# One comparison per chunk of 14 one-hots in the histogram of a graph layer

## The edit

A copy of the coarse ids of the columns is kept as f16. The 14 `tensor_scalar` comparisons of a chunk, each of 125 ids with one column's f32 value as its scalar, become one `tensor_tensor` comparison of 14 x 125 elements: the 125 ids repeated 14 times, with the 14 column values each repeated 125 times. Homes, waits between engines and signals stay as they were. TensorE's program is not touched.

```diff
+            coarse_h = tmp("coarse_h", [P, COLS], F16)
...
-            V.tensor_copy(coarse_ids[:], bucket_i[:]).then_inc(s_plan, 1)
+            V.tensor_copy(coarse_ids[:], bucket_i[:])
+            V.tensor_copy(coarse_h[:], coarse[:, 0:COLS]).then_inc(s_plan, 1)
             dve.wait_ge(s_plan, 17)
-            for c in range(COLS):
-                if c % CHUNK == 0 and c >= HOMES * CHUNK:
-                    dve.wait_ge(s_count_mm, c // CHUNK - HOMES + 1)
-                last = V.tensor_scalar(is_coarse[c // CHUNK % HOMES][:, c % CHUNK, :], coarse_ids[:], coarse[:, c:c + 1], None,
-                                       ALU.is_equal)
-                if c % CHUNK == CHUNK - 1:
-                    last.then_inc(s_is_coarse, 1)
+            for k in range(COLS // CHUNK):
+                if k >= HOMES:
+                    dve.wait_ge(s_count_mm, k - HOMES + 1)
+                V.tensor_tensor(is_coarse[k % HOMES], coarse_ids[:].unsqueeze(1).to_broadcast([P, CHUNK, COARSES]),
+                                coarse_h[:, k * CHUNK:(k + 1) * CHUNK].unsqueeze(2).to_broadcast([P, CHUNK, COARSES]),
+                                ALU.is_equal).then_inc(s_is_coarse, 1)
```

## What the kernel has to compute

```python
x = normal(50000, 128); src, dst = randint(50000), randint(50000)   # edges sorted by dst
edge_input = concatenate([x[row], x[col], edge_attr], axis=-1)      # row = src, col = dst
h = silu(edge_input @ eW1 + eb1)
m_ij = silu(h @ eW2 + eb2)
agg = segment_sum(m_ij, row, num_segments=50000)
update = silu(concatenate([x, agg], axis=-1) @ nW1 + nb1) @ nW2 + nb2
out = layernorm(x + (x + update))
```

## Where the time went without the edit

| what | us |
|---|---|
| median of 3 runs | 1602.62 (1601.33 to 1607.79) |
| span of the profiled execution | 1611.9 |
| TensorE matmuls busy | 1213.7 (75%) |
| GpSimd busy | 1023.1 (63%) |
| VectorE busy | 780.3 (48%) |
| ScalarE busy | 458.8 (28%) |
| first one-hot of the histogram starts at | 20.95 |
| write of `before_tile` starts at | 160.75 |
| first matmul on a group's windows starts at | 171.76 |

### One profiled run, no edit

One profiled execution on the slowest core, in us unless ns is written; L12 is line 12 of the kernel. 1 busy time (PEld: TensorE's weight loads), 2 busy tenths in 40 slices (PEclk: granted clock), 3 DMA queues, 4 the chain that ended last, 5 costly groups with the idle time before them and its releaser, 6 DMA issues.

```text
span 1611.9 us, 24482 instructions
## 1 busy us (share of the span) xinstructions
PE 1213.7 (75%) x6825; PEld 873.1 (54%) x6825; DVE 780.3 (48%) x3182; ACT 458.8 (28%) x846; POOL 1023.1 (63%) x1267
## 2 busy tenths in 40 slices
PE   1224487778788787888878887877877869999995
PEld 1224255545455454555555544544545559888884
DVE  7448434433443434434344333333333439888885
ACT  0000111122222222222222221211222227777775
POOL 7471745555556565555555665666666548998996
PEclk9999888999999999999988997998999979999998
DMA  9991443456666566565555655654655349999994
GB/s 379 413 413 40 134 151 119 135 159 191 186 186 198 176 189 190 178 191 182 182 183 178 181 177 155 183 179 142 195 168 166 90 138 399 411 413 412 411 406 180
DMA packets 175501, 352.97 MB, mean 219 GB/s; under 512 B 30350, under 2 KB 81855, under 8 KB 175364
## 3 DMA queue, kind: packets, MB, share of 16 engines
q1 hardware_dynamic: 128740, 230.97, 43.4%
q10 hardware_dynamic: 21600, 68.32, 10.6%
q0 software_dynamic: 25024, 52.10, 10.2%
HBM read 235.21 MB, written 116.06 MB: 218 GB/s over the span
## 4 chain that ended last, share of the span: by engine, by line
PE 41%; another core or an unknown queue 19%; issue 15%; DVE 7%; POOL 6%; ACTq 6%; DMA 3%; ACT 1%; POOLq 0%; SPq 0%; DVEq 0%
PE psum L658 11%; ACTq L763 6%; PE psum L702 5%; PE psum L681 4%; PE psum L732 4%; PE psum L704 4%; PE psum L689 3%; DMA ring<-table 3%; PE psum L700 3%; PE psum L714 3%; PE psum L646 3%; POOL windows L613 2%; PE psum L747 2%; DVE same L993 2%
## 5 line engine op out<-in xcount | busy, mean ns | idle before, releaser
L539 POOL DMA_INDIRECT table<-qs,pos x391 | 387.8, 992 | 361.6 <-DVE qs L1021 262.5
L496 POOL DMA_INDIRECT ring<-x_d,idx_src x391 | 380.5, 973 | 169.9 <-issue 117.8
L658 PE MATMUL psum<-work,windows 128*128 128x128 f32 x1568 | 241.6, 319 | 173.3 <-issue 164.7
L658 PEld LDWEIGHTS psum<-work,windows 128*128 128x128 f32 x1568 | 228.6, 229 | 244.3 <-issue 244.3
L977 DVE COPY work<-psum 128x512 f32<-128x512 f32 x98 | 67.8, 691 | 471.4 <-remote 300.1
L732 PE MATMUL psum<-work,ring 128*128 128x80 f32 x1250 | 157.5, 280 | 26.6 <-DVE work L1041 22.4
L732 PEld LDWEIGHTS psum<-work,ring 128*128 128x128 f32 x1250 | 149.6, 196 | 35.4 <-issue 22.7
L1021 DVE COPY qs<-psum 128x512 f32<-128x512 f32 x98 | 67.6, 690 | 188.2 <-remote 174.9
L681 PE MATMUL psum<-xT_in,w_self 128*128 128x320 f32 x314 | 128.7, 495 | 24.4 <-issue 19.6
L784 ACT COPY u_out<-psum 128x320 f32<-128x320 f32 x129 | 54.9, 426 | 290.4 <-remote 242.5
L773 ACT COPY work<-psum 128x512 f32<-128x512 f32 x98 | 57.4, 586 | 277.2 <-PE psum L658 194.3
(11 more groups left out here) (120 smaller groups left out, 1572.0 us busy)
## 6 DMA issues: line engine op xcount, KB each, us to landing
windows<-x_d SPq DMA_DIRECT2D x392, 128.0 KB
ring<-table SPq DMA_DIRECT2D x79, 528.0 KB, 10.6
table<-empty ACTq DMA_DIRECT2D x9, 4224.0 KB
edge_rows<-edges_dram SPq DMA_DIRECT2D x98, 384.0 KB
xT_in<-xT_d SPq DMA_DIRECT2D x78, 320.0 KB
out<-windows ACTq DMA_DIRECT2D x78, 320.0 KB, 6.1
u_dram<-u_out SPq DMA_DIRECT2D x64, 320.0 KB
own_x<-x_d SPq DMA_DIRECT2D x48, 320.0 KB, 8.3
```

The lines of the kernel that those rows point to most:

```text
L496: pool.indirect_dma_start(rows, None, x[:, :], bass.IndirectOffsetOnAxis(ap=idx[:, g * TILES + t:g * TILES + t + 1], axis=0)).then_inc(don ...
L539: pool.indirect_dma_start(table[:, :], bass.IndirectOffsetOnAxis(ap=pos[:, g * TILES + t:g * TILES + t + 1], axis=0), q[g % Q][:, t, :], None,
L658: last = nc.tensor.matmul(p_dst[:, t * P:(t + 1) * P], window[g % WINDOWS][:, t, r * D:(r + 1) * D], pick[g % 2][:, r, t * P:(t + 1) * P], ...
```

## Expected

The prediction took the setup before the loop as the bound, both engines waiting for instructions in slow stretches. Savings of 11.6 us on the histogram and about 3.5 on scans gave 1,602.6 - 15 = 1,588 us, range 1,579 to 1,599.

## Timing with the edit

New time over old: 0.9845, so faster.

| | before | after |
|---|---|---|
| median, us | 1602.13 (1601.33 to 1607.79, 4 runs) | 1577.96 (1574.37 to 1579.48, 4 runs) |
| ratio | | 0.9845, 95% interval 0.9816 to 0.9875 |
| span of the profiled execution | 1611.9 | 1572.9 |

The kernel is 24.2 us faster, 1.55%, clear of the interval. The two profiled spans differ by more, 39.0 us: the profiled execution of before was longer than any of its four timed ones (highest 1607.79), that of after is the shortest of four.

The account below looks back on a forecast made before the run.

Parts of the forecast that it names:

- the histogram end 11.6 us earlier: Setup before the loop: in the last quick stretch, 7.7 chunks at 1.66 us take 12.8 us, not 24.4, saving 11.6 us.
- The slow stretches would stay on TensorE: Setup, 41 to 69 and 91 to 131 us: TensorE keeps 392 matmuls and waits for instructions, so stays nearly as slow.
- Long comparisons hold up the gathers: Setup: gathers delayed up to 2 us each, slow stretches grow by more than is saved, 1,606 us; chance of slower 0.05.
- VectorE done well before 131 us, then 1.66 us per chunk on TensorE: Setup: VectorE runs ahead into the 18 homes; TensorE's chunks then take 1.66 us in place of 2.29.
- The size of a comparison: Setup, VectorE: one comparison of 1,750 elements takes about 2.1 us, at the rate of the 904-wide one, 1,101 ns.
- Scans of three banks move ahead of the last matmul and save 3.5 us: End of setup: scans of three banks, 4.72 us behind the last matmul, move ahead of it, about 3.5 us more saved.
- All that the groups wait for moves with the histogram: From setup into the loop over groups: everything the groups wait for moves by the same saving, 1,602.6 - 15 = 1,588 us.

## Looking back

### Why the prediction was right in direction and wrong in size and mechanism

The forecast was 1,588 us, range 1,579 to 1,599, faster with a chance of 0.80. Measured were 1577.96 us against 1602.13: faster, by 24.2 us where some 15 were forecast, just below the range. The forecast had the histogram end 11.6 us earlier, with its slow stretches kept, put 3.5 us of scans on top, and had all else move with it. The histogram ended 79.2 us earlier, the slow stretches in it vanished, and the time followed GpSimd's gathers. That a sum of other terms came within 10 us is chance.

**The main cause.** GpSimd gathers the source rows of the first 28 groups with 112 indirect transfers, one after the other, and only then scatters group 0's messages; the rest of the kernel follows that first scatter. Before, GpSimd stood still for 47.7 us in its two pauses for the histogram. After, it doesn't stand still for it at all, because the histogram is done at 76.4 us in place of 155.6. The bill for the start of the 112th gather, 200.5 us before and 175.6 after: 47.7 us of pauses less, 28 gathers 1.59 us long in place of 0.95 (28 x 0.64 = 17.9 us more), one further wait of 9.2 us in place of 4.0 (5.2 more), in sum 24.6 of the 24.9 us. The first scatter moved by 29.3 us, from 210.7 to 181.4. The other 4.4 us lie behind the 112th gather, where GpSimd waits for group 0's messages: in six of the seven kernels run the scatter came 4.7 to 10.2 us after that gather, 1.5 us after the copy of these messages.

From the first scatter to the last group's copy the seven kernels took 1,076 to 1,095 us. That spread of 19 us is nearly as large as the gain, so the first scatter sets the time only to within it. The test: in the kernel after, GpSimd was stopped for 39.8 us until group 0's messages were ready. The histogram still ended at 77 us and the messages were copied at 126 us in place of 180, but the first scatter came at 207.2 us, right behind the last gather, and the kernel took 1618.1 us in one run, slower than before beside it (1606.7).

**The slow stretches would stay on TensorE.** This is the step that failed. In the kernel before, TensorE ran only 14 matmuls from 41 to 69 us and 33 from 91 to 131 us, and the forecast kept these stretches nearly as slow, because both engines wait for instructions there and TensorE keeps its 392 matmuls. The stretches vanished (209 matmuls from 41 to 69 us), and the number of comparisons is not the reason: with all 392 short comparisons kept and the gathers set 1.89 us apart in place of 1.25, the same 28 us saw 148 matmuls in place of 14, and the kernel took 1587.8 us, ratio 0.9891, where the change has 0.9845. The other way round, with the comparison cut into three so that gathers follow each other at 1.30 to 1.44 us again, TensorE got one instruction per 0.7 us and the histogram ended at 135.2 us. It is no loading of instructions either: from 41 to 69 us of the kernel before, the DMA's queues moved this and no instruction packet:

```profile
q10 hardware_dynamic: 2438, 10.10, 89.2%
q0 software_dynamic: 708, 1.44, 13.3%
```

The Trainium skill's page "Runtime: NRT & Kernel Launch", section "Instruction fetch mechanics", says that instructions come in blocks of 16 KiB and that their loading is mostly hidden; the trace agrees on the block in one of its two instruction queues (56 packets with 0.92 MB, 16.4 KB each; the other's 81 packets have 0.66 MB, 8.1 KB each), and neither queue has a packet in this stretch.

**Long comparisons hold up the gathers.** The forecast named this, but as the way to a slower kernel (1,606 us). It happened: a gather starts every 1.89 us, the pitch of the comparisons, in place of 1.25. It cost GpSimd 17.9 us and was what freed the other engines. The Trainium skill's page "SBUF — State Buffer", section "Who interferes with whom", says that a VectorE instruction with two inputs in SBUF contends with a GpSimd instruction that reads SBUF; the gathers' 1.59 us beside comparisons and 0.95 us right behind them agree with that. The same section reports a probe in which `tensor_tensor`, the instruction of these comparisons, did not stall transfers of this kind; here each gather took 0.64 us longer beside it, and the measurement decides.

**VectorE done well before 131 us, then 1.66 us per chunk on TensorE.** VectorE was done at 74.6 us, but never ran ahead of TensorE, whose chunks came 1.89 us apart, 1.66 of work and 0.24 of waiting for the comparison. The size of a comparison was right, 1.976 us against about 2.1.

**Scans of three banks move ahead of the last matmul and save 3.5 us.** They did not, since VectorE and TensorE ended together: the last scans lie behind the last matmul as before, 4.72 us of them.

**All that the groups wait for moves with the histogram.** Wrong. The histogram ended 79.2 us earlier, the first matmuls on a group's windows came 70 us earlier (101.9 in place of 171.8), but group 0's messages only 29.3. In between GpSimd was still gathering every 1.25 us, and the engines got little done: 46 matmuls from 100 to 125 us, 8 from 125 to 150, none from 150 to 172. They moved again at 171.5 us, 9 us after the 108th gather had ended, and GpSimd's own wait of 9.2 us ended at the same moment. The terms of the sum should have been GpSimd's pauses (47.7 us less) against its longer gathers (17.9 more) and this wait (5.2 more).

**Why pauses had been there.** With GpSimd's two pauses taken out and nothing else changed, the kernel before is slower, 1634.5 us against 1615.6 beside it: the gathers go out 1.25 us apart, the slow stretch lasts until 153 us and the histogram until 194.5. So the pauses were not waste that anyone could drop; the change does without them because it spaces the gathers while the histogram runs.

**What stays open.** Of the 39.0 us between the two profiled spans, 29.3 lie ahead of the first scatter and 9.0 between it and the last group's copy; those 9.0 are within the 1,076 to 1,095 us that the kernels show there, and no run shows a cause for them. The medians differ by 24.2 us only. What it is in closely spaced gathers that holds the other engines' instructions up was not found. Each timed execution of the changed kernels has the span and clock of a profile, so no run shows whether the slow stretches exist without the profiler.

### What to carry to other kernels

Follow the engine that issues the indirect transfers as a chain of its own: sum its waits and its transfers until its first dependent output, and price a change by what it does to that sum. A pause of that engine for another engine's result is time on that chain, but see first what else the pause buys: here it let the histogram run. Where other engines idle by "issue", look at how close its gathers follow each other before counting anyone's instructions.

### What the runs showed of the hardware

- While gathers were issued 1.25 to 1.44 us apart for longer than some 10 us, TensorE took in its instructions one at a time, 0.7 or 1.4 us apart, and so did VectorE where its instructions were shorter than that; at 1.89 us this was never seen. It starts late (before: gathers at most 1.34 us apart from 18.4 us on, first gap over 1 us at 31.9 us) and ends late: without pauses, the 104th gather started at 137.5 us, and the gaps lasted until 153.2 us, while the DMA moved 1 packet from 140 to 153 us, one of instructions.

```profile
151.83 0.26 DVE L894 TENSOR_SCALAR qs<-coarse_ids,coarse 128x125 f16<-128x125 f16 x1 [0.44 <-issue]
151.85 0.17 PE L625 MATMUL psum<-is_fine,work 128*125 128x5 f16 x1 [1.93 <-issue]
...
153.25 6.04 PE L625 MATMUL psum<-is_fine,qs 128*125 128x5 f16 x56 [1.24 <-issue]
```

- A DMA share of 1.03 (412 GB/s) by itself did not slow TensorE: a chunk's 14 matmuls took 1.66 us beside it, as they did in the kernel before at a share of 0.02, and 209 ran in 28 us.
- A gather beside comparisons is not always let in between two of them. Beside comparisons of 1,750 elements each took 1.59 us, but one gather took 8.42 us beside those of 5 columns and one 27.62 us beside those of 2 columns. Both were the first behind a pause of GpSimd, and both ended 0.9 us after VectorE's last comparison (at 79.4 and 102.0 us; the comparisons ended at 78.5 and 101.1).
- An f16 comparison with both inputs repeated took 1.976 us for 1,750 elements, 1.13 ns an element; an f32 subtraction on plain tiles took 1.101 us for 904, 1.22 ns each. The two rates are close; operation, type and input pattern differ at once, so no run shows what the 16-bit type does by itself.
